# Five groups of 28 edge tiles as dense blocks, instead of four, in two propagations of a graph network

### What does this kernel compute?

```python
h = relu(layernorm(x))
# two weighted propagations with a dense layer each
h = segment_sum((h @ W1)[src] * edge_weight[:, None], dst)
h = segment_sum((h @ W2)[src] * edge_weight[:, None], dst)
x = x + h
h = relu(layernorm(x))
# one typed propagation: a two-layer network per relation, then sum by destination
S = h[src]
for r in range(2):
    msgs = where(rel == r, relu(relu(S @ W_rel[r].T + b) @ W_rel[r].T + b), msgs)
agg = segment_sum(msgs, dst)
gates = agg @ W_ih.T + b_ih + b_hh        # an LSTM cell, then three dense layers
x = x + mlp(lstm(gates))
```

### What was edited?

The last 140 tiles, in place of 112, are built as five dense blocks for the first two propagations, which gather 63 quads each. The first three blocks are stored, and come back in the second propagation. A block's products take 10 or 11 quads' slots, before 10 to 17. The blocks are named by their place in `parts` and their build, the chunks' starts are set anew, and the range checks follow the new windows. The third propagation's tables are the same.

```diff
-PASS_QUADS = (70, 70, 84)
-GATHERED = PASS_QUADS[0] * QUAD
-BUILT = COLS - GATHERED
+PASS_QUADS = (63, 63, 84)
+FIRST_BUILT = 252
+BUILT = COLS - FIRST_BUILT
...
-CLEARS = ((0, 0, 1), (0, 4, 5), (0, 28, 3), (0, 43, 3), (1, 50, 5), (1, 61, 5), (2, 21, 2), (2, 36, 2))
-BUILDS = ((0, 1, 10), (0, 11, 17), (0, 31, 13), (0, 46, 12), (2, -4, 9), (2, 5, 12), (2, 23, 15), (2, 38, 14))
+Building = namedtuple("Building", "prop first slots group relation place")
+BUILDS = (Building(0, 1, 9, 0, None, 0), Building(0, 10, 11, 1, None, 1), Building(0, 23, 9, 2, None, 0),
+          Building(0, 34, 9, 3, None, 1), Building(0, 45, 8, 4, None, 0),
+          Building(2, -4, 9, 3, 0, 1), Building(2, 5, 12, 4, 0, 0), Building(2, 23, 15, 3, 1, 1),
+          Building(2, 38, 14, 4, 1, 0))
...
-PRODUCTS = ((0, 11, 17, 0), (0, 28, 15, 1), (0, 44, 14, 2), (0, 58, 10, 3),
-            (1, 4, 14, 2), (1, 18, 14, 3), (1, 32, 14, 1), (1, 46, 14, 0),
-            (2, 6, 15, 2), (2, 21, 15, 3), (2, 41, 14, 2), (2, 55, 14, 3))
-FIRST_SECOND, FIRST_THIRD = 4, 8
+CLEARS = ((0, 0, 1), (0, 4, 5), (0, 21, 2), (0, 32, 2), (0, 43, 2), (1, 46, 5), (1, 56, 5), (2, 21, 2), (2, 36, 2))
+
+Product = namedtuple("Product", "prop first slots place build")
+PRODUCTS = (Product(0, 10, 11, 0, 0), Product(0, 21, 11, 1, 1), Product(0, 32, 11, 0, 2), Product(0, 43, 10, 1, 3),
+            Product(0, 53, 10, 0, 4),
+            Product(1, 4, 10, 0, 4), Product(1, 14, 10, 1, 3), Product(1, 24, 10, 0, 2), Product(1, 34, 10, 1, 1),
+            Product(1, 44, 10, 0, 0),
+            Product(2, 6, 15, 1, 5), Product(2, 21, 15, 0, 6), Product(2, 41, 14, 1, 7), Product(2, 55, 14, 0, 8))
...
+KEPT = (0, 1, 2)
+LOADS = {7: 6, 8: 7, 9: 8}
...
-BOTH = (17, 17, 21)
-
-STARTS = tuple({4 * c + 5: c for c in range(17)} for _ in range(2)) + ({4 * c + 9: c for c in range(0, 20, 2)},)
-STARTS[0].update({31: 18, 43: 19, 59: 20, 63: 21, 68: 22, 70: 23, 71: 24, 72: 17})
-STARTS[1].update({35: 22, 39: 23, 43: 24, 47: 20, 51: 21, 63: 18, 67: 19, 72: 17})
+BOTH = (15, 15, 21)
+
+STARTS = ({4 * c + 5: c for c in range(15)}, {4 * c + 5: c for c in range(15)}, {4 * c + 9: c for c in range(0, 20, 2)})
+STARTS[0].update({23: 16, 35: 17, 39: 18, 47: 19, 55: 20, 62: 21, 63: 15, 64: 22, 65: 23, 66: 24})
+STARTS[1].update({19: 24, 27: 22, 31: 23, 35: 20, 39: 21, 47: 18, 51: 19, 55: 17, 59: 16, 65: 15})
...
-            def load_part(n, piece):
+            def load_part(n, pieces):
...
+                sp.wait_ge(group_applied, LOADS[n])
+                for a in range(pieces[0] * PIECE, pieces[1] * PIECE, PIECE):
+                    sp.dma_start(parts[own.place][:, a:a + PIECE, :].rearrange("p c n -> p (c n)"),
+                                 kept_parts[i, :, a * WINDOW:(a + PIECE) * WINDOW]).then_inc(part_loaded[n], 16)
...
                 if p == 1:
                     c, d, end = ORDER[1][a], ORDER[1][b], PASS_QUADS[1]
-                    rel_second(a - 1, ORDER[1][a - 1], 0, end)
-                    rel_second(a - 1, ORDER[1][a - 1], 1, end)
-                    turn(a, c, end)
+                    rel_first(a, c, 0, end)
+                    rel_first(a, c, 1, end)
                     complete(1, d)
                     apply(b, d, end)
-                    rel_first(a, c, 0, end + 1)
-                    rel_first(a, c, 1, end + 1)
+                    rel_second(a, c, 0, end + 1)
+                    rel_second(a, c, 1, end + 1)
                     turn(b, d, end)
-                    rel_second(a, c, 0, end + 2)
-                    rel_second(a, c, 1, end + 2)
                     rel_first(b, d, 0, None)
```

More of the change, by code:

```diff
@@ L1 @@
+from collections import namedtuple
 from contextlib import ExitStack, contextmanager
@@ new lines @@
+PRODUCTS = (Product(0, 10, 11, 0, 0), Product(0, 21, 11, 1, 1), Product(0, 32, 11, 0, 2), Product(0, 43, 10, 1, 3),
[3 more added lines that the diff above has]
+            Product(2, 6, 15, 1, 5), Product(2, 21, 15, 0, 6), Product(2, 41, 14, 1, 7), Product(2, 55, 14, 0, 8))
+FIRST_SECOND = sum(product.prop == 0 for product in PRODUCTS)
+FIRST_THIRD = sum(product.prop < 2 for product in PRODUCTS)
@@ new lines @@
+KEPT = (0, 1, 2)
+LOADS = {7: 6, 8: 7, 9: 8}
+FIRST_QUAD = (0, PASS_QUADS[0], PASS_QUADS[0] + PASS_QUADS[1])
+PASS_BLOCKS = tuple(-(-quads * QUAD // BLOCK) for quads in PASS_QUADS)
+FIRST_BLOCK = (0, PASS_BLOCKS[0], PASS_BLOCKS[0] + PASS_BLOCKS[1])
+BOTH = (15, 15, 21)
+STARTS = ({4 * c + 5: c for c in range(15)}, {4 * c + 5: c for c in range(15)}, {4 * c + 9: c for c in range(0, 20, 2)})
+STARTS[0].update({23: 16, 35: 17, 39: 18, 47: 19, 55: 20, 62: 21, 63: 15, 64: 22, 65: 23, 66: 24})
+STARTS[1].update({19: 24, 27: 22, 31: 23, 35: 20, 39: 21, 47: 18, 51: 19, 55: 17, 59: 16, 65: 15})
@@ L84 @@
 ORDER = tuple(tuple(starts[q] for q in sorted(starts)) for starts in STARTS)
-NEEDS = ({17: 1, 18: 1, 19: 2, 20: 3, 21: 3, 22: 4, 23: 4, 24: 4},
-         {22: 6, 23: 6, 24: 6, 20: 7, 21: 7, 18: 8, 19: 8, 17: 8},
-         {20: 12, 22: 12, 24: 12})
+NEEDS = ({15: 1, 16: 1, 17: 2, 18: 2, 19: 3, 20: 4, 21: 4, 22: 5, 23: 5, 24: 5},
+         {24: 6, 22: 7, 23: 7, 20: 8, 21: 8, 18: 9, 19: 9, 17: 10, 16: 10, 15: 10},
+         {20: 14, 22: 14, 24: 14})
 LATE = 20
-LATE_PARTS = ((0, 16), (18, 22))
+LATE_PARTS = ((0, 15), (16, 21))
+LAST_QUAD = PASS_QUADS[1] - 1
+LAST_START = (BOTH[1] + 1) * P - WIDE
 def take_quad(c):
@@ L166, in build @@
         first_root = sb("first_root", [P, 1])
-        flags = sb("flags", [P, 13])
+        flags = sb("flags", [P, 17])
         flag_sum = sb("flag_sum", [P, 1])
@@ L222, in build @@
                 quad_gap = sb("quad_gap", [P, QUADS])
+                quad_first = sb("quad_first", [P, QUADS])
                 lane_i = sb("lane_i", [P, 1], I32)
@@ L261, in build @@
         late_stored, messages_stored = sem("late_stored"), sem("messages_stored")
-        part_stored = [sem(f"part_stored{i}") for i in range(PARTS)]
-        part_loaded = [sem(f"part_loaded{i}") for i in range(PARTS)]
+        part_stored = [sem(f"part_stored{i}") for i in range(len(KEPT))]
+        part_loaded = {n: sem(f"part_loaded{n}") for n in LOADS}
         mid_loaded = sem("mid_loaded")
@@ L362, in cleared_by, with uses_before @@
             return (u + 1) * PIECES
-        def group_of(u):
-            return (u, None) if u < GROUPS_BUILT else (2 + u % 2, (u - GROUPS_BUILT) // 2)
+        def uses_before(u):
+            own = BUILDS[u]
+            return max((n + 1 for n, product in enumerate(PRODUCTS)
+                        if product.place == own.place and product.build < u and product.prop <= own.prop), default=0)
         def bank_copied(n):
@@ L415, in keep_part @@
                 sp.wait_ge(accumulated, built_by(u))
-                sp.dma_start(kept_parts[u, :, :], parts[u][:].rearrange("p c n -> p (c n)"))\
-                    .then_inc(part_stored[u], 16)
+                i = KEPT.index(u)
+                sp.dma_start(kept_parts[i, :, :], parts[BUILDS[u].place][:].rearrange("p c n -> p (c n)"))\
+                    .then_inc(part_stored[i], 16)
             def load_mid():
@@ L426, in load_mid @@
                         .then_inc(mid_loaded, 16)
-            def load_part(n, piece):
[L430 to L435, removed]
+            def load_part(n, pieces):
+                own = PRODUCTS[n]
+                i = KEPT.index(own.build)
+                sp.wait_ge(part_stored[i], 16)
+                sp.wait_ge(group_applied, LOADS[n])
+                for a in range(pieces[0] * PIECE, pieces[1] * PIECE, PIECE):
+                    sp.dma_start(parts[own.place][:, a:a + PIECE, :].rearrange("p c n -> p (c n)"),
+                                 kept_parts[i, :, a * WINDOW:(a + PIECE) * WINDOW]).then_inc(part_loaded[n], 16)
             def store_messages(n, c):
@@ L465, in _ @@
                         keep_part(0)
-                    if n == 7:
+                    if n == 6:
                         keep_part(1)
+                    if n == 9:
+                        keep_part(2)
                     if n < LATE:
@@ L474, in _ @@
                     store_messages(n, c)
[L475 to L479, removed]
+                    if n in (2, 3):
+                        load_part(7, ((0, 2), (2, PIECES))[n - 2])
+                    if n in (6, 7):
+                        load_part(8, ((0, 2), (2, PIECES))[n - 6])
+                    if n in (11, 12):
+                        load_part(9, ((0, 2), (2, PIECES))[n - 11])
                 sp.wait_ge(messages_stored, 16 * CHUNKS)
@@ L641, in _ @@
                                     .to_broadcast([P, GROUPS_BUILT, GROUP]), ALU.subtract).then_inc(split_step, 1)
[L644 to L648, removed]
+            t = FIRST_BUILT
+            limits = ((PASS_QUADS[2] * QUAD - QUAD, (BOTH[2] + 1) * P - WIDE, ALU.is_gt),
+                      (t, 15 * P, ALU.is_lt), (t, 18 * P - WINDOW - 1, ALU.is_gt),
+                      (t + GROUP, 17 * P, ALU.is_lt), (t + GROUP, 20 * P - WINDOW - 1, ALU.is_gt),
```

(88 more changed lines are left out.)

22 lines of the change are left out of this document (9 added, 13 removed).

### What does the profiler show before the change?

How to read it: one execution, slowest core, us unless ns; L and a number is a source line. 1 busy time by engine, 2 the same in 40 slices (tenths; PEclk the granted TensorE clock), 3 DMA queues, 4 the chain that set the end, 5 groups by cost and what they waited for, 6 DMA issues and landing times.

```text
span 1222.2 us, 17723 instructions
## 1 busy us (share of the span) xinstructions
PE 951.9 (78%) x5634; PEld 699.1 (57%) x5634; DVE 616.7 (50%) x2393; ACT 293.7 (24%) x709; POOL 865.5 (71%) x914
## 2 busy tenths in 40 slices
PE   0577767878876478797899988799788879988776
PEld 0345555656664256575777766367566557766454
DVE  7584653756623233333434453887456647434231
ACT  4320122130111022222334455102221301211222
POOL 3777777777773777777777773677777777777770
PEclk9998998999998599999999999889999979999878
DMA  8536336343333543554554443633333463333431
GB/s 274 157 110 218 113 109 227 109 117 109 115 116 109 161 116 113 166 159 143 168 188 131 128 120 90 200 106 105 112 115 113 113 209 113 115 112 106 121 112 39
DMA packets 76185, 163.63 MB, mean 134 GB/s; under 512 B 16631, under 2 KB 45366, under 8 KB 75703
## 3 DMA queue, kind: packets, MB, share of 16 engines
q0 software_dynamic: 43008, 117.50, 33.1%
q1 hardware_dynamic: 33079, 44.93, 10.9%
HBM read 139.74 MB, written 22.63 MB: 133 GB/s over the span
## 4 chain that ended last, share of the span: by engine, by line
PE 70%; issue 13%; DVE 10%; ACT 4%; DVEq 1%; DMA 1%; SPq 1%; ACTq 0%
PE dense_ps L1522 22%; PE quad_ps L1291 10%; PE build_ps L1492 9%; PE window_ps L1305 8%; DVE sel L751 3%; PE ps_a L1320 2%; PE ps_a L1335 2%; PE ps_a L1383 2%; PE ps_c L1358 2%; PE ps_a L1369 2%; PE ps_c L1369 2%; PE ps_b L1383 2%; PE ps_c L1383 1%; DVE part L904 1%; PE ps_a L1391 1%
## 5 line engine op out<-in xcount | busy, mean ns | idle before, releaser
L556 POOL DMA_INDIRECT rows<-table_messages,msg_idx x336 | 322.9, 961 | 124.3 <-issue 101.8
L556 POOL DMA_INDIRECT rows<-table_hidden,src_idx x280 | 268.1, 958 | 98.7 <-issue 98.4
L556 POOL DMA_INDIRECT rows<-table_mid,src_idx x280 | 265.2, 947 | 100.0 <-issue 84.4
L1522 PE MATMUL dense_ps<-part,hid 128*128 128x256 f32 x1200 | 304.4, 396 | 5.9 <-issue 3.5
L1291 PE MATMUL quad_ps<-rows,sel 128*32 128x256 f32 x1792 | 154.3, 417 | 176.6 <-issue 147.8
L1522 PEld LDWEIGHTS dense_ps<-part,hid 128*128 128x128 f32 x1200 | 232.6, 198 | 57.4 <-issue 21.8
L772 DVE TENSOR_TENSOR acc<-window_ps,acc 128x128 f32 x224 | 64.1, 286 | 367.5 <-PE window_ps L1305 367.5
L1053 ACT ACTIVATE spread_rows<-quad_ps 128x256 f32<-128x256 f32 x224 | 85.8, 383 | 654.6 <-PE quad_ps L1291 635.2
L904 DVE TENSOR_TENSOR part<-build_ps,part 128x300 f32 x224 | 104.2, 465 | 154.7 <-PE build_ps L1492 154.0
L1492 PE MATMUL build_ps<-keyed,lo_hot 128*128 128x300 f32 x448 | 165.2, 466 | 15.7 <-DVE part L904 12.6
L1305 PEld LDWEIGHTS window_ps<-spread,spread_rows 128*128 128x128 f32 x896 | 145.0, 207 | 41.9 <-ACT spread_rows L1053 21.1
(11 more groups left out here) (188 smaller groups left out, 845.9 us busy)
## 6 DMA issues: line engine op xcount, KB each, us to landing
kept_parts<-part SPq DMA_DIRECT2D x2, 3200.0 KB, 11.5
part<-kept_parts SPq DMA_DIRECT2D x10, 640.0 KB
hid<-table_messages SPq DMA_DIRECT2D x2, 3072.0 KB
table_messages<-out_rows SPq DMA_DIRECT2D x23, 256.0 KB
rows<-table_messages,msg_idx POOLq DMA_INDIRECT x336
rows<-table_hidden,src_idx POOLq DMA_INDIRECT x280
rows<-table_mid,src_idx POOLq DMA_INDIRECT x280
nodes<-x SPq DMA_DIRECT2D x5, 640.0 KB, 7.4
```

Source lines behind the costliest of these rows:

```text
L556: pool.indirect_dma_start(rows[:, slot, s, :], None, table[p][:, :], bass.IndirectOffsetOnAxis(ap=index, axis=0))\
L1522: last = nc.tensor.matmul(dense_ps[:, k * WINDOW:(k + 1) * WINDOW], hid[:, c, k * P:(k + 1) * P], parts[n % PARTS][:, c, :], start=(c == 0 ...
```

### How fast was the old version?

| | |
|---|---|
| median of 3 runs | 1222.34 us (1221.85 to 1223.87) |
| the profiled execution | 1223.97 us, span 1222.2 us |
| TensorE busy | 951.9 us (78%), mean granted clock 0.933 |
| GpSimd busy | 865.5 us (71%) |
| VectorE busy | 616.7 us (50%) |
| ScalarE busy | 293.7 us (24%) |
| chain of work that ended last | TensorE 70%, issue 13%, VectorE 10%, ScalarE 4% |

### What was expected?

GpSimd's gather issue was taken to bound the first two propagations. Of 70 us freed, 8 and 13 go back to TensorE in the first and second, 2 to a longer end: 47 us gained, 1175 us, range 1160 to 1196.

### Faster or slower?

The kernel now needs 2.8% less time.

The changed kernel takes 1187.41 us (median of 4 runs, 1185.95 to 1189.91) against 1222.09 us for the one before in the same comparison: a ratio of 0.9716, 95% interval 0.9699 to 0.9733. That is faster by 34.7 us, where 47 were forecast; the range of 1160 to 1196 us holds it.

A forecast was written before the change was run, and what follows sets the result against it.

The forecast's parts named there:

- The rate of the gathers: First two propagations: GpSimd's issue sets the rate, 1.25 us a gather, 5.0 us a quad; 56 fewer free 70 us at most.
- The first propagation: First propagation: TensorE's added builds and products make 5.04 us a quad, 8 us back; a longer end, 2 us.
- The second propagation: Second propagation: added products make TensorE's quad 5.1 to 5.45 us over some 44 quads, 5 to 20 us back, say 13.
- The third block's store and its load lie under the gathers: Extra block's transfers, including a 3.2 MB load: hidden under the gathers, with no time put back for them.
- The slower rival: Build, accumulation and quad steps stop overlapping: 5.8 us a quad on TensorE over 100 quads, 80 us back, 1232 us; chance 0.06.

### Why was the prediction right in its direction, and 12 us short?

**The main cause.** The kernel got 34.7 us faster because the gathers that GpSimd issues set the rate of the first two propagations, and 56 fewer of them, at 1.25 us, free 70 us. Half of it was taken back because TensorE got an extra block to build and two extra sets of products: where the layers of two series of node chunks run between the quads of the second propagation, a quad of four gathers took TensorE 6.16 us, 5.54 before the change, against 5.0 us for its gathers. Both halves were tried. With half of the dense products left out the kernel before stayed at 1223.5 us (ratio 1.000), so TensorE had no part in its limit; the same cut in the changed kernel brought 1155.1 us, 3 us from the full 70. With the dense products alone cut back to the earlier count, 200 in each of the two, the changed kernel took 1166.1 us.

**The rate of the gathers: right.** The forecast took 1.25 us a gather and 5.0 us a quad from GpSimd's rows; with half of the products left out of the changed kernel the second propagation's gathers ran 1.25 us apart, 5.0 us a quad.

The Trainium skill, in "DMA: Bandwidth & Descriptors", section "SWDGE vs HWDGE vs iDMA", says that descriptors of indirect transfers are computed by a program on GpSimd; the trace fits, as a gather of 128 rows kept GpSimd busy for 0.946 and 0.962 us in the mean of the two propagations, though it does not show what GpSimd does in that time.

**The first propagation: the size near, the cause only in part.** The forecast gave 8 us back to TensorE there, for 5.04 us of work a quad and more where nine quads build a block, and 2 us to a longer end, a gain of 25 us up to the next gather. The trace shows 27.4: 4.9 us back in the gathers, 2.7 behind them. But TensorE's work alone did not take the 4.9 us. With all stores and loads of blocks left out, and builds and products as they were, GpSimd waited 0.3 us for TensorE in place of 7.5, and the gathers ran 317.5 us in place of 322.1. It took the work and the stalls around the stores together; that the size came near is in part luck.

**The second propagation: this term was too small, and its step failed at the count of quads.** The forecast took 4.77 us of work and waiting for a quad of the kernel before, because it shared 85 us out over 17 quads, the number that GpSimd gathers in that time. TensorE's rows of those 85 us hold 120 records of the quads' multiplication at eight a quad: 15 quads. So the quad took TensorE 5.0 us of work and 0.4 of waiting for ScalarE, 5.4 in all, and in this stretch it was already slower than its gathers; the ring of four quads hid that. The added products were sized rightly: 0.69 us a quad forecast, 0.63 measured (16.9 us in ten quads before, 23.2 after). 5.4 and 0.69 make 6.1 us a quad where 5.1 to 5.45 were forecast; 6.16 were measured.

The gathers gave 19.7 of their 35 us back, where 13 were forecast, and the next gather came 4.0 us later behind the last one, which the forecast put at nothing here: a gain of 11.3 us, not 22. That 19.7 still lies in the stated 5 to 20 us is luck: the pace was missed by more than the range allowed, but only some 27 quads took TensorE about 6 us or more, and not 44, and the ring took up part of the lag. The wait for ScalarE ahead of the transposes is on TensorE's path: with the transposes moved behind the products a quad took 5.91 us and the kernel 1179.3. But it was hardly longer than before the change (4.9 us in ten quads, 4.7 before).

**"The third block's store and its load lie under the gathers": this step failed for the load.** GpSimd kept its rate, as the forecast had it; but TensorE did not. While the first two pieces of the third block's load moved, TensorE stood for 4.13 us at 466 us, and then ran at a granted clock of 0.69 for the next 4.6 us. Around the third block's store no wait of TensorE was longer than 0.51 us. While the first two blocks were stored, which the forecast did not count, TensorE stood too, for 3.97 us and for 2.36 and 1.13, and without the transfers it did not. The kernel before had such stalls (6.80 and 7.46 us) and made them up out of its spare time: with all its stores and reloads left out it was no faster (ratio 0.9991). The changed kernel has less spare time: with all six transfers left out it took 1178.2 us, 9 us less, of which 4.9 lay in the first propagation and 3.4 in the second.

The Trainium skill, in "DMA: Bandwidth & Descriptors", section "SWDGE vs HWDGE vs iDMA", says that transfers issued by GpSimd and by the other engines' queues use the same 16 DMA engines, and that each engine takes turns between its queues. The trace fits the first part, with a DMA share of 0.98 at 379 GB/s while TensorE stood; no run here shows the turns. Right behind the stall the multiplication of a quad's rows took 1.08 us, against 0.64 at a granted clock of 1.00. The Trainium skill, in "TensorE: Matmul & The Clock Gate", section "What's actually happening", says that the clock is 2.4 GHz while TensorE is busy and half of that after idleness. The trace agrees: a mean of 0.69 lies between the two levels, after 4.13 us in which TensorE stood.

**The slower rival** had builds, VectorE's accumulation and the quad's own steps no longer overlap, so that a quad takes TensorE 5.8 us over 100 quads, 1232 us in all. Its pace was reached, 6.16 us, but without that cause, as no block is built there, and only for some 27 quads of the second propagation.

The three parts measured one by one (a fifth of the products 21 us, transfers 9, transposes 8) need not add up, as each relieves the same engine. How much of the 9 us is the third block's was not tried by itself.

### What carries over to other kernels?

When work moves from the engine that limits to the one beside it, cost the second engine with everything that it waits for, not only its new instructions: a wait that was free while it had slack, as for late gathered rows, counts once it limits. Count the work of an engine by its own records: the number of quads that GpSimd gathers in a stretch is not the number that TensorE finishes, as a ring between the two can hide that one falls behind. A quick test for which engine limits a stretch is to leave out part of the other engine's work: here that changed the kernel before by nothing and the one after by 32 us. A wait that a trace shows on the slack engine tells where the next limit will hurt.

### What did the runs show of the hardware?

A plain transfer of a block from or to memory stalled TensorE ahead of gathered rows, though no instruction waited for the block and the gathers' issue went on at 0.95 us each: 4.13 us of idle TensorE at two pieces of 640 KB, 7.46 us at a store of 3.2 MB. That the transfer delays the rows of gathers issued around it is inferred; that it causes the stalls is shown, as they are gone without it (no wait above 1.11 and 1.89 us in the same places). The idle time costs twice: the granted clock was 0.69 in the 4.6 us behind the stall of 4.13.
